# Who makes the low halves of the feature tiles, and when the second head's powers are loaded

### What does this kernel compute?

```python
q, k, v = ...                                  # 8 heads, 16 dimensions, 1152 rows
diff = q[:, :, :, None, :] - k[:, :, None, :, :]
s = jnp.where(near0, R, jnp.sin(R * safe) / safe)
score = jnp.prod(s, axis=-1)                   # over the 16 dimensions
a4 = score ** 4
attn = a4 / (jnp.sum(a4, axis=-1, keepdims=True) + EPS)
out = jnp.einsum('bhqk,bhkd->bhqd', attn, v)
```

### What was edited?

Tiles 1, 3, 5 and 7 of a body are handled in another way. ACT first scales the product in place by GSCALE in a pass of its own and then copies it to the high half with scale 1; both passes now stand after the first square of that step. POOL subtracts the high half from it, one step later (steps 5, 11, 17 and 23) than DVE did. DVE keeps tiles 0, 2, 4, 6 and 8. The one semaphore of the low halves becomes two, and SP waits for that of the tile's engine. In SP's list the powers of the next body's second head are issued in front of the trig loads of tiles 7 and 8, and no longer behind them and behind an output and the values.

```diff
--- before.py
+++ after.py
@@ -511,6 +511,7 @@
 TILES = 2 * 2 * PF // GROUPS
 SLOTS = 3
 EVERY = UNITS // TILES
+POOLED = (1, 3, 5, 7)
 CROSS = 2 * PF // GROUPS
 
 
@@ -589,7 +590,8 @@
         w_in = [sem("f_w_in0"), sem("f_w_in1")]
         v_in = [sem("f_v_in0"), sem("f_v_in1")]
         out_stored = [sem("f_out_stored0"), sem("f_out_stored1")]
-        multiplied, high, rest, evened = sem("f_multiplied"), sem("f_high"), sem("f_rest"), sem("f_evened")
+        multiplied, high, evened = sem("f_multiplied"), sem("f_high"), sem("f_evened")
+        rest_by_dve, rest_by_pool, scaled_up = sem("f_rest_by_dve"), sem("f_rest_by_pool"), sem("f_scaled_up")
         chain_filled, exponent_filled, first_filled, last_filled = (sem("f_chain_filled"), sem("f_exponent_filled"),
                                                                     sem("f_first_filled"), sem("f_last_filled"))
         job_made, high_made, job_done = sem("f_job_made"), sem("f_high_made"), sem("f_job_done")
@@ -607,11 +609,21 @@
                         sp.dma_start(where[:], A[what]).then_inc(consts_in, 16)
                     sp.dma_start(r_[:, 0:1], A["R"].to_broadcast([P, 1])).then_inc(consts_in, 16)
 
+                    def rest_made(g, tile):
+
+                        if tile < 0:
+                            g, tile = g - 1, tile + TILES
+                        if tile in POOLED:
+                            sp.wait_ge(rest_by_pool, len(POOLED) * g + POOLED.index(tile) + 1)
+                        else:
+                            own = [t for t in range(TILES) if t not in POOLED]
+                            sp.wait_ge(rest_by_dve, len(own) * g + own.index(tile) + 1)
+
                     def load_uv(g, tile):
 
                         slot = tile % SLOTS
                         if not (type(g) is int and g == 0 and tile < SLOTS):
-                            sp.wait_ge(rest, TILES * g + tile - SLOTS + 1)
+                            rest_made(g, tile - SLOTS)
                         for head, side, i, j, count, at in runs_of(tile):
                             of = lambda a, b, two: S["trig"][side][a:b, two].rearrange("f b h p n -> (b h) f p n")[
                                 bass.ds(2 * g + head, 1)].rearrange("o f p n -> (o f) p n")
@@ -622,7 +634,7 @@
                     def store_feat(g, tile):
 
                         slot = tile % SLOTS
-                        sp.wait_ge(rest, TILES * g + tile + 1)
+                        rest_made(g, tile)
                         for head, side, f, count, at in stores_of(tile):
                             rows = S["feat"].rearrange("h s a f p n -> h s a (f p) n")[bass.ds(2 * g + head, 1)]
                             for which in range(2):
@@ -688,6 +700,8 @@
                                 store_feat(j, TILES - 1)
                             else:
                                 store_feat(j + 1, tile - 1)
+                            if tile >= TILES - 2:
+                                load_pows(2 * j + 3, tile - TILES + 2)
                             load_uv(*((j + 1, tile + 2) if tile + 2 < TILES else (j + 2, tile + 2 - TILES)))
                             if tile == 0:
                                 load_head(2 * j + 1, j, 1)
@@ -706,9 +720,6 @@
                             if tile == 7:
                                 out_group(j, 1)
                                 load_v(2 * j + 2, j + 1, 0)
-                                load_pows(2 * j + 3, 0)
-                            if tile == 8:
-                                load_pows(2 * j + 3, 1)
 
                     load_pows(1, 1)
                     body(0, True)
@@ -872,9 +883,13 @@
 
                         slot = tile % SLOTS
                         act.wait_ge(multiplied, TILES * g + tile + 1)
+                        if tile in POOLED:
+                            nc.scalar.activation(uu[:, slot, :], uu[:, slot, :], ACT.Copy, scale=GSCALE).then_inc(scaled_up, 1)
+                            act.wait_ge(scaled_up, len(POOLED) * g + POOLED.index(tile) + 1)
                         if not (type(g) is int and g == 0 and tile < SLOTS):
                             act.wait_ge(feat_stored[slot], 16 * (slot_sum(STORES_OF, slot, TILES) * g + slot_sum(STORES_OF, slot, tile)))
-                        nc.scalar.activation(part[:, slot, 0, :], uu[:, slot, :], ACT.Copy, scale=GSCALE).then_inc(high, 1)
+                        nc.scalar.activation(part[:, slot, 0, :], uu[:, slot, :], ACT.Copy,
+                                             scale=1.0 if tile in POOLED else GSCALE).then_inc(high, 1)
 
                     def exponent_ahead(u, w):
 
@@ -937,11 +952,13 @@
                             if (w - 2) % KT == KT - 1 and not (first and w < 2):
                                 read_sums(*((j, w - 2) if w > 1 else (j - 1, STEP + w - 2)))
                             last_ahead(u + 1)
-                            if w % EVERY == 1:
+                            if w % EVERY == 1 and w // EVERY not in POOLED:
                                 split_high(j + 1, w // EVERY)
                             first_ahead(u + 1, w + 1)
                             if not (first and w == 0):
                                 square(u - 1, w - 1)
+                            if w % EVERY == 1 and w // EVERY in POOLED:
+                                split_high(j + 1, w // EVERY)
                             if w in JOBS:
                                 ahead, side, i = JOBS[w]
                                 exponent_job(2 * j + ahead, ahead % 2, side, i)
@@ -980,13 +997,14 @@
                         slot = tile % SLOTS
                         dve.wait_ge(high, TILES * g + tile + 1)
                         nc.vector.scalar_tensor_tensor(part[:, slot, 1, :], uu[:, slot, :], GSCALE, part[:, slot, 0, :],
-                                                       ALU.mult, ALU.subtract).then_inc(rest, 1)
+                                                       ALU.mult, ALU.subtract).then_inc(rest_by_dve, 1)
 
                     for side in range(2):
                         for i in range(NQ):
                             exponent_job(0, 0, side, i)
                     for tile in range(TILES):
-                        split_rest(0, tile)
+                        if tile not in POOLED:
+                            split_rest(0, tile)
                     def step(j):
                         for w in range(STEP):
                             u = STEP * j + w
@@ -1004,7 +1022,7 @@
                                 if c == 5 and w in JOBS:
                                     ahead, side, i = JOBS[w]
                                     exponent_job(2 * j + ahead, ahead % 2, side, i)
-                                if c == 5 and w % EVERY == 1:
+                                if c == 5 and w % EVERY == 1 and w // EVERY not in POOLED:
                                     split_rest(j + 1, w // EVERY)
 
                     step(0)
@@ -1024,6 +1042,12 @@
                         pool.wait_ge(uv_in[slot], 16 * (slot_sum(LOADS_OF, slot, TILES) * g + slot_sum(LOADS_OF, slot, tile + 1)))
                         nc.gpsimd.tensor_tensor(uu[:, slot, :], uu[:, slot, :], vb[:, slot, :], ALU.mult).then_inc(multiplied, 1)
 
+                    def split_rest(g, tile):
+
+                        slot = tile % SLOTS
+                        pool.wait_ge(high, TILES * g + tile + 1)
+                        nc.gpsimd.tensor_tensor(part[:, slot, 1, :], uu[:, slot, :], part[:, slot, 0, :], ALU.subtract).then_inc(rest_by_pool, 1)
+
                     def even(h, side):
 
                         pool.wait_ge(pows_in[side], 48 * (h + 1))
@@ -1045,6 +1069,8 @@
                         even(0, side)
                     for tile in range(TILES):
                         multiply(0, tile)
+                        if tile - 1 in POOLED:
+                            split_rest(0, tile - 1)
                     even(1, 0)
                     join(0, 0)
 
@@ -1055,6 +1081,8 @@
                             join(STEP * j + w + 1, w + 1)
                             if w % EVERY == 0:
                                 multiply(j + 1, w // EVERY)
+                            if w % EVERY == 2 and w // EVERY in POOLED:
+                                split_rest(j + 1, w // EVERY)
                             if w in EVENS:
                                 ahead, side = EVENS[w]
                                 even(2 * j + ahead, side)
```

### What does the profiler show before the change?

One profiled execution on the slowest core, in us unless ns is written; L12 is line 12 of the kernel. 1 busy time (PEld: TensorE's weight loads), 2 busy tenths in 40 slices (PEclk: granted clock), 3 DMA queues, 4 the chain that ended last, 5 costly groups with the idle time before them and its releaser, 6 DMA issues. The chain is left out here.

```text
span 7245.5 us, 98899 instructions
## 1 busy us (share of the span) xinstructions
PE 5477.8 (76%) x25869; PEld 2309.8 (32%) x25869; DVE 5787.0 (80%) x6423; ACT 4356.3 (60%) x5646; POOL 4655.7 (64%) x2209
## 2 busy tenths in 40 slices
PE   2110069888888888888888888888888888885787
PEld 1110023333333333333333333333333333332555
DVE  5443069999988989998999889999999999995444
ACT  4332057777666667676776666767766777773121
POOL 2222168878777877787777777877877888772000
PEclk6555589999999999999999999999999999996666
DMA  6889555555555555555555555555555555553100
GB/s 167 208 209 225 179 161 172 165 164 168 162 166 167 166 162 165 166 168 164 165 167 160 163 161 165 165 163 163 170 164 164 169 171 164 165 169 110 28 22 23
DMA packets 303806, 1140.45 MB, mean 157 GB/s; under 512 B 36941, under 2 KB 67892, under 8 KB 288756
## 3 DMA queue, kind: packets, MB, share of 16 engines
q1 hardware_dynamic: 303220, 1133.75, 53.6%
HBM read 797.41 MB, written 343.39 MB: 157 GB/s over the span
## 5 line engine op out<-in xcount | busy, mean ns | idle before, releaser
L766 PE MATMUL f_slots<-f_wq,f_wk 108*128 108x384 f16 x13828 | 3082.8, 333 | 576.2 <-DVE f_prod L1002 229.3
L1002 DVE SCALAR_TENSOR_TENSOR f_prod<-f_slots,f_prod 128x768 f32<-128x768 f32 x2592 | 2457.7, 948 | 277.0 <-PE f_slots L766 274.3
L1002 DVE SCALAR_TENSOR_TENSOR f_expo<-f_slots,f_expo 128x768 f32<-128x768 f32 x2592 | 2462.0, 950 | 199.4 <-PE f_slots L766 129.4
L1042 POOL TENSOR_TENSOR f_prod<-f_prod,f_expo 128x768 f32<-128x768 f32 x864 | 1843.8, 2134 | 567.5 <-DVE f_prod L1002 555.7
L766 PEld LDWEIGHTS f_slots<-f_wq,f_wk 108*128 108x128 f16 x13828 | 1048.2, 98 | 2773.0 <-DVE f_prod L1002 986.9
L1036 POOL TENSOR_TENSOR f_expo<-f_expo,f_last 128x768 f32<-128x768 f32 x865 | 1575.0, 1821 | 286.1 <-ACT f_last L898 275.1
L891 ACT ACTIVATE f_prod<-f_slots 128x768 f32<-128x768 f32 x865 | 699.2, 808 | 886.5 <-PE f_slots L766 886.4
L898 ACT ACTIVATE f_last<-f_slots 128x768 f32<-128x768 f32 x865 | 701.9, 811 | 679.5 <-PE f_slots L766 647.5
L757 PE MATMUL f_slots<-f_ex 98*128 98x384 f16 x5190 | 1003.0, 329 | 63.0 <-ACT f_prod L891 38.1
L1025 POOL TENSOR_TENSOR f_uu<-f_uu,f_vb 128x1152 f32<-128x1152 f32 x297 | 785.2, 2644 | 73.2 <-DMA f_vb<-s_ktrig 52.5
L905 ACT ACTIVATE f_pow<-f_prod,f_r 128x768 f32<-128x768 f32 x864 | 803.3, 930 | 24.9 <-POOL f_prod L1042 24.9
(11 more groups left out here) (131 smaller groups left out, 3050.9 us busy)
## 6 DMA issues: line engine op xcount, KB each, us to landing
f_wq<-s_feat SPq DMA_DIRECT2D x195, 648.0 KB
f_wk<-s_feat SPq DMA_DIRECT2D x195, 648.0 KB
s_feat<-f_part SPq DMA_DIRECT2D x396, 288.0 KB, 11.1
f_uu<-s_qtrig SPq DMA_DIRECT2D x301, 216.0 KB
f_vb<-s_qtrig SPq DMA_DIRECT2D x301, 216.0 KB
f_uu<-s_ktrig SPq DMA_DIRECT2D x297, 216.0 KB
f_vb<-s_ktrig SPq DMA_DIRECT2D x297, 216.0 KB
f_odd<-s_qpows SPq DMA_DIRECT2D x66, 576.0 KB
```

What stands on the lines that cost most here:

```text
L766: mm = nc.tensor.matmul(slots[:, slot, k, 0:QC], wk[:, par, pair, kt], wq[:, par, pair, q], start=True, stop=True)
L1002: nc.vector.scalar_tensor_tensor(limb, slots[:, CHAIN_SLOTS[c % 2], :, 0:QC], GNORM, limb, ALU.mult, ALU.mult).then_inc(chained, 1)
L1042: nc.gpsimd.tensor_tensor(prod[:, w % RING], prod[:, w % RING], expo[:, w % RING], ALU.mult).then_inc(completed, 1)
```

### How fast was the old version?

| | before |
|---|---|
| Median time, us | 7239.95 |
| Profiled execution, us | 7247.34 |
| Its span, us | 7245.5 |
| Mean granted TensorE clock, share of full | 0.883 |
| PE busy | 5477.8 us (76%) |
| DVE busy | 5787.0 us (80%) |
| ACT busy | 4356.3 us (60%) |
| POOL busy | 4655.7 us (64%) |
| DMA, mean over the span | 157 GB/s |

### What was expected?

The prediction took DVE's serial chain, stopped once a body by POOL's wait for powers, as the bound: 9.5 + 5.1 - 3 = 11.6 us a body, 371 us in 32, less about 10 us; 7240 - 361, about 6880 us, range 6790 to 7000.

### Did it help?

Change in run time: +0.63%.

The changed kernel takes 7288.68 us (median of 6 runs, 7269.34 to 7300.23); beside it the kernel before took 7245.77 us (6 runs). The ratio is 1.0063, with a 95% interval from 1.0047 to 1.0079: slower by about 43 us, where 6880 us had been forecast.

A forecast was written before the change was run, and what follows sets the result against it.

The forecast's parts named there:

- DVE's serial chain bounds the kernel, and the powers' wait is a stall of the engines that can be regained, 9.5 us a body.: In the steady part, DVE's six products a step; POOL's once-a-body wait of 10.5 us stops them, 9.5 us regained.
- The powers land about 25 us earlier.: Issued directly behind tile 6's low-half store, powers land before POOL's step 26, some 25 us earlier; 9.3 us needed.
- Four low halves off DVE save 5.1 us.: On DVE, moving four low halves a body to POOL saves 4 x 1.27 = 5.1 us.
- ACT's two passes cost 3 us a body.: Between ACT's squares, about 2.3 us stand together per such tile and TensorE waits; charged 3 us a body.
- POOL stays below the period.: POOL gets four operations, some 10.6 us a body, loses about 1 us per stretched product, and stays close below the period.
- The way to slower: late powers and exposed passes, 7375 us.: Powers still late, ACT's 2.3 us exposed in four steps against 1.27 us saved: +133 us; slower by over 0.5%: chance 0.03.

### Why was the prediction wrong?

**The main cause.** Two things bound this kernel at nearly the same period, and the prediction left out the one and had the other far too small; either alone took most of the forecast gain.

The first is on the side of the transfers. In the kernel before, SyncE's serial list of transfers was full: 167.3 of the 176.3 us of a body went into issuing and the short gaps between issues, with single issues of trig rows of 7 us and more behind the large feature loads. Moving the powers forward in a full list only moved the wait. With that edit alone POOL's wait for the powers went (237.4 to 6.1 us in 4000 us), TensorE's wait for the second head's features rose from 11.8 to 193.0 us, and the kernel took 7256.64 us beside 7239.02 us. With each feature load then cut to half its columns and nothing else changed, issuing fell from 153.3 to 79.8 us a body and the time to 6921.2 us.

The second is the engines' own path, which the two passes of ScalarE made longer. With the cut loads in both, the four tiles took a body from 165.5 to 174.3 us, 8.8 us more, and the time from 6921.2 to 7180.28 us. So even with the transfers out of the way the whole change came to 2.2 us a body below the 176.5 us of the kernel before, where 11.6 us had been forecast. With the full loads it ended at 177.3 us a body, with both limits in play.

**Point by point.**

- *DVE's serial chain bounds the kernel, and the powers' wait is a stall of the engines that can be regained, 9.5 us a body.* This is the first step that failed. The local effect was as forecast (step 0 fell by 10.2 us), but the wait was the place at which a full list showed, not a loss by itself: with the powers moved alone, step 8 grew by 8.6 us and step 4 by 1.4 us, and the body by 1.0 us. The trace of the kernel before had the sign of it: issues of trig rows at 0.7 us and at 7 us, and SP's list almost without long gaps (9.1 us a body).
- *The powers land about 25 us earlier.* Right: they were issued at step 20.7 where they had been issued near step 25, and POOL no longer waited for them. (The trig loads that they now stand in front of are those of tiles 0 and 1 that the next body makes, and not those of tiles 7 and 8.)
- *Four low halves off DVE save 5.1 us.* In their own steps they saved 4.0 us, 1.0 us each where 1.27 us was taken.
- *ACT's two passes cost 3 us a body.* This is the second step that failed: the mechanism was named and its size missed. The steps behind the four tiles grew by 10.7 us together, 2.7 us each. With one of the two passes taken away three of them fell to about 6.5 us, where the kernel before has 5.4 to 5.7 us. Net of DVE's saving the four tiles cost 8.8 us a body once the loads were cut, where the prediction had them gain 2.1 us. That the passes were moved behind the square as well was not tested by itself.
- *POOL stays below the period.* Right: it was busy 3245 of 4000 us. Its subtraction took 2.38 us. With it put back on DVE the time stayed at 7302.48 us, but there DVE waited 1.6 us a tile for ScalarE's passes, so this alone does not clear POOL. With one of ScalarE's passes gone and POOL's subtraction still there, three of the four steps were 0.8 to 1.1 us above those before; more than that a step POOL's new work did not cost.
- *The way to slower: late powers and exposed passes, 7375 us.* The powers came in time, and the passes were exposed by more than this way had: the four pairs of steps grew by 6.7 us net, where it had 4 x (2.3 - 1.27) = 4.1 us. The measured 7289 us came about in another way, through both limits above.

**What the 43 us are.** From the first chain product to the end of the last, the profiled executions took 5613 us before and 5659 us after, so the attention stage holds it, some 1.4 us a body. With the powers alone it was 5643 us. How the remaining few us a body split between the list and the engines' path can't be read off, since each hides in the other; that was left open.

**How a full list is recognized.** Before the change SP spent 152.4 of 176.3 us of a body issuing, although the mean share of the DMA engines was only 0.55. The Trainium skill, page "Perfetto Trace Analysis", section "What "DMA-bound" means", counts a kernel as bound by its DMA sequencer when the issuing engine's own track is solid with DMA slices, and says that such a slice is the generation of descriptors and not the movement of data. With the first the trace agrees. With the second the runs do not: under the halved loads a body still took about 7430 packets (some 430 of them feature rows, of 9216 bytes instead of 18432), and issuing fell from 153.3 to 79.8 us, so the length of an issue hung on the data under way. For why so low a mean share goes with a full queue, the Trainium skill, page "DMA: Bandwidth & Descriptors", section "Why a DMA increments its semaphore by 16 and not by 1", gives a rule: a transfer runs on the largest number of DMA engines up to 16 that divides, on both its sides, the slowest dimension that is longer than one. By that page an estimate for the feature loads of 36 rows is 12 of 16 engines. No run here shows the engines apart, so this was not tested.

### What carries over to other kernels?

Before a wait for a transfer is counted as time to be won, look at the queue that issues it: where, as here, its list has almost no long gaps and equal issues take ten times their shortest duration, reordering it may only move the wait to the next consumer. One run with bytes taken away tells whether the list sets the time; then look again at who waits for whom.

Work taken from the busiest engine is only gained if it does not put a pass into an engine that stands in the same step's loop; here 1.15 us cost 1.7 us, because TensorE's next products, and with them the chain, stood behind it. Two passes that ran side by side on two engines cost once; put behind each other on one engine they lengthened the next step by 2.7 us and saved 1.0 us in their own.

When several edits that should differ by 100 us and more all end within 50 us, stop pricing them and look for a second limit; one run that lightens it tells more than any of them.

### What did the runs show that was not expected?

- In the kernel before, an issue of 32 trig rows took SP 0.67 us or up to 17.98 us, by what was ahead in the queue. Removing about 4 MB of a body's 29 MB (165 GB/s over 176.5 us) nearly halved the issuing time, from 153.3 to 79.8 us. From 2000 to 6000 us the kernel before always had a packet under way; with the halved loads and the earlier powers none was for 4.1% of that time.
- POOL's completing product took 1.82 us, but 2.77 us in the mean of the 204 that met a low half on DVE. The Trainium skill, page "GPSIMD Engine Reference", section "1. Specifications", names this contention with DVE instructions that have two inputs in SBUF. The trace agrees: DVE's low half reads two tiles of SBUF, and beside DVE's chain products, which read one operand from PSUM, POOL's product stayed at 1.82 us. What counts is the meeting and not the number of low halves: the mean of all completing products fell from 2.136 to 1.973 us with four of nine low halves off DVE, and was 1.973 us as well with all nine on DVE but those four some 1.6 us later.
- DVE's remaining low halves rose from 1445 to 1550 ns in the mean after the change.
